# Rows written in place, values computed once, and routing from compares and max8, with six shared tiles ahead of the expert pairs

## The chip, the cores and the metric

The kernel runs on one core of a Trainium2 chip. The time is the device time of one execution in microseconds; the profiler's span runs from the first to the last instruction and is a little shorter. Engines: TensorE (PE, its weight loads PEld), VectorE (DVE), ScalarE (ACT), GpSimd (POOL) and SyncE (SP), which only issues DMAs here.

## The reference

Two parts in series on 2 x 512 tokens of width 256: gated linear attention with post-layernorm, then a mixture of experts with post-layernorm.

```
q, k, v = x @ Wq, x @ Wk, x @ Wv          # 16 heads of 16
gk = log_sigmoid(x @ Wg1 @ Wg2 + bg2) / 16
per chunk of 64 tokens, G = cumsum(gk):
    o = (Q exp(G) scale) @ S  +  tril(Qh @ Kh^T) @ V
    S = S * exp(glast) + (K exp(glast - G))^T @ V
o = rmsnorm per head(o) * silu(x @ Wgate);   x1 = layernorm(x + o @ Wo)

scores = softmax(x1 @ gate_w.T);  top 6 of 64 experts per token
each expert takes its first 64 tokens, in the order of tokens
routed = sum over choices of weight * down(silu(gate(x1)) * up(x1))
out = layernorm(x1 + routed + shared_mlp(x1))
```

## The kernel before

The 1024 tokens are NT = 8 tiles of 128. Each engine has its own program, written out by hand; engines meet through semaphores, and the order of calls in each engine's `tile_step(i, par)` is the order of its queue. A letter m, i or par in brackets is a tile, a step or a buffer parity. All is float32.

**The loop over tiles.** `run_tiles` walks steps i = -2 to 9. Step i works on several tiles at once: state, attention and output of tile i, projections and scores of tile i+1, low rank and gate of tile i+2, the output projection and first layernorm (giving x1) of tile i-1, and the routing of tile i-2. On TensorE a step is state(i), values(i+1), out_proj(i-1), queries_keys(i+1), attend and attend_state(i), count(i-2), t_x1(i-1) (transpose of x1), low_rank and output_gate(i+2), scores(i+1), decay_in(i+2), t_k(i+1), t_o(i), logits(i-1). All its products go through the helper at L447; t_x1 is L555, t_k L455, t_o L473. On VectorE causal (L966) copies the masked scores, queried_state (L999) and closing_state (L1008) pass the state on, log_sigmoid is L1013, decay L1017, decayed L1027 to L1033, post_sum to post_norm (L973 to L984) make x1, squares and gated (L953 to L961) the normalized output.

**Values.** `values` makes the 128 x 256 values twice over in the PSUM tile VO, in the layout that attention wants, with 8 matmuls of 64 rows (16 pieces in the trace). `ev_v` on ScalarE copies them into Vbd and Vz.

**Routing.** ScalarE copies logits to lg. VectorE takes the eight largest with max, their indices with max_index, turns them to float, builds a one-hot [128, 6, 64], sums it to sel, and after TensorE's `count` (a triangular matmul over sel and one over the earlier tiles' sum, into PX) multiplies the counts by the one-hot (pm) and reduces them to the six positions. `place_end` turns them into slot numbers expert * 64 + position, or beyond the end if an expert is full. The weights come from ScalarE's softmax.

**Rows.** x1 is written to one of two buffers x1s. ScalarE copies it to x1_all (keep_x1), later from there into rows[par] (fill_rows, which waits until the scatters of tile m-2 have landed), and copies x1T to x1T_all (keep_x1T). VectorE adds weights, indices and destinations. A row has 256 + 18 numbers. GpSimd's `dispatch(m)` (L416) sends tile m's rows with six indirect DMAs to `slot_rows` in DRAM.

**After the loop.** `run_shared` makes the shared MLP of tiles EARLY = 0 to 4, two of them begun in the last steps: gate and up on TensorE, silu on ScalarE (L905), sh_h on VectorE (L1088), down, and the addition to x1 (L1096). Then SP loads slot rows, and `run_pairs` walks 32 pairs of experts: transpose, gate and up, silu, transpose, down, weight, and one indirect DMA per pair (L438) into `choice_rows`. The pair looks its weight and its destination up in the row by comparing the expert's number. Then the shared tiles LATE = 5 to 7, and the combine: choice rows of a tile are loaded, halves are added on VectorE (L1189), three products and the base on TensorE, statistics (L1194) and norm (L1200) on VectorE. SP also loads the experts' weights, paced by semaphores of the loop and, later, of the pairs.

Of the kernel before, what the change touches and what calls it, by code (L numbers as in the profile page):

```python
# [14 lines left out]
P = 128  # L15
# [6 lines left out]
C = 64  # L22
# [8 lines left out]
ROW = HID + 3 * K  # L31
WCOL, ICOL, DCOL = HID, HID + K, HID + 2 * K
# [9 lines left out]
C_ID, C_BLK, C_TRI, C_ONE, C_CAUS, C_SCAN, C_EI, C_D, C_ECOL, C_PAR, C_EPS, C_END = np.cumsum(  # L42
    [0, P, P, P, P, C, KC * P, E, NT * K, NP, 2, 1]).tolist()


def constants():
# [5 lines left out]
    c[:, C_TRI:C_TRI + P] = p[:, None] < p[None, :]  # L52
    c[:, C_ONE:C_ONE + P] = 1.0
    c[:, C_CAUS:C_CAUS + C] = p[:, None] % C <= np.arange(C)[None, :]
# [45 lines left out]
def build(nc, consts, x, xT_in, Wq, Wk, Wv, Wg1, Wg2, Wgate, Wo, norm_w, gate_wT, sg_wT, su_wT, sd_wT, gup, down, out):  # L100
# [4 lines left out]
    with ExitStack() as ctx:  # L105
# [27 lines left out]
        eps_col = cst[:, C_EPS:C_EPS + 1]  # L133

# [45 lines left out]
        ysum = sb("ysum", [P, 1])  # L180
        nmean = sb("nmean", [P, 1])
        dev2 = sb("dev2", [P, HID])
        vsum = sb("vsum", [P, 1])
        v_ln = sb("v_ln", [P, 1])
        rstd = sb("rstd", [P, 1])
        x1s = [sb(f"x1s{b}", [P, HID]) for b in range(2)]
        x1T = sb("x1T", [P, KC, P])
        x1_all = sb("x1_all", [P, NT, HID])
        rows = [sb(f"rows{b}", [P, ROW]) for b in range(2)]
        idx_f = sb("idx_f", [P, K])  # L190
# [9 lines left out]
        oh = sb("oh", [P, K, E])  # L200
        sel = sb("sel", [P, E])
        sel_acc = sb("sel_acc", [P, E])
        pm = sb("pm", [P, K, E])
        pos = sb("pos", [P, K])
        over = sb("over", [P, K])
        slot_f = sb("slot_f", [P, K])
        slot_u = [sb(f"slot_u{b}", [P, K], U32) for b in range(2)]
# [14 lines left out]
        base = x1_all  # L222

        cin = [wgu_r[:, 2 * m:2 * m + 2, :, :].rearrange("p a b n -> p (a b n)") for m in range(NT)]
        half_sum = [x1T_all[:, b * K // 2:(b + 1) * K // 2, :].rearrange("p a n -> p (a n)") for b in range(2)]
# [10 lines left out]
        OG = VO  # L236
        XTb, GUb, DNb = (tA, tB), (QK, VO), (PX, X7)
# [8 lines left out]
        for n in ("ident cst xT0 xT w_low w_val w_gate w_qk w_out w_ffn nw xall fill zero pre prefilled wo_ready low1 "  # L246
                  "lowp low Vp V zp qk absd expd lnd gk Dc ex ab kh qh kbd khTp Kt sc am fc Pp T0 T1 U "
                  "og sq sigm qbd ms msl rs sgt on of oTp oT Wop y mv vs vl rst x1 x1Tp x1T x1c x1Tc lgp lg mx ix nmx es idx oh "
                  "sel wr cum acc pm pos sf slot xrow rec "
                  "xtp xt gu sig hid hTp hT dn ev wd dsel dest "  # L250
                  "sgp sil shh sdp base hsum csp bnf mvf vfl rsf res").split():
            s[n] = sem("s_" + n)
# [6 lines left out]
        EARLY = range(0, 5)  # L259
        LATE = range(5, NT)  # L260
# [6 lines left out]
        def run_tiles(body):  # L267

            for i in range(-2, NT + 2):
# [106 lines left out]
        def _(pool):  # L376
# [12 lines left out]
            pool.memset(sel_acc[:, :], 0.0).then_inc(s["pre"], 1)  # L389
            for b in range(B):  # L390
                pool.memset(Sst[:, b * (TPB + 1), :], 0.0).then_inc(s["pre"], 1)
            def fill_choice_rows():
# [17 lines left out]
            def dispatch(m, par):  # L410
                pool.wait_ge(s["xrow"], m + 1)
# [3 lines left out]
                for k in range(K):  # L415
                    pool.indirect_dma_start(slots, bass.IndirectOffsetOnAxis(ap=slot_u[par][:, k:k + 1], axis=0),  # L416
                                            rows[par][:, :], None, bounds_check=last_slot,
                                            oob_is_err=False).then_inc(d_scat[par], 16)

            def tile_step(i, par):  # L420
# [4 lines left out]
                if alive(i - 2, NT):  # L425
                    dispatch(i - 2, par)
            last_slot, last_part = pool.to_reg(E * CAP - 1), pool.to_reg(T * K - 1)
# [17 lines left out]
        def _(pe):  # L445
# [45 lines left out]
            def values(m, par):  # L491
# [4 lines left out]
                for a in range(2):  # L496
                    for c in range(KC):
                        tokens = xT[:, m, c, a * C:(a + 1) * C]
                        for h in range(2):
                            o, w = VO[h * C:(h + 1) * C, a * HID:(a + 1) * HID], wv[:, c, :]  # L500
                            if a != h:
                                o, w = (t.rearrange("p (u h d) -> p u h d", h=2, d=D)[:, :, h, :] for t in (o, w))
                            last = mm(o, tokens, w, c == 0, c == KC - 1)
# [36 lines left out]
            def state(m, par):  # L540
# [4 lines left out]
                if alive(m - 3, NT):  # L545
                    pe.wait_ge(s["pm"], m - 2)
# [5 lines left out]
            def t_x1(m, par):  # L552
                pe.wait_ge(s["x1"], m + 1)
                for c in range(KC):
                    last = pe.transpose(X7[:, c * P:(c + 1) * P], x1s[par][:, c * P:(c + 1) * P], ident)  # L555
                last.then_inc(s["x1Tp"], 1)

            def count(m, par):
                pe.wait_ge(s["sel"], m + 1)
                if alive(m - 1, NT):  # L560
                    pe.wait_ge(s["acc"], m)
                    pe.wait_ge(s["pm"], m)
                if alive(m + 2, NT):
                    pe.wait_ge(s["U"], 2 * m + 6)
                mm(PX[:, 0:E], tri, sel[:, :], True, False)
                mm(PX[:, 0:E], ones, sel_acc[:, :], False).then_inc(s["cum"], 1)
# [19 lines left out]
            def logits(m, par):  # L586
# [3 lines left out]
                if alive(m - 1, NT):  # L590
                    pe.wait_ge(s["lg"], m)
                for c in range(KC):
                    last = mm(X7[:, HID:HID + E], x1T[:, c, :], gwT[:, c, :], c == 0, c == KC - 1)
                last.then_inc(s["lgp"], 1)

            def shared_in(m, halves):
                par = m % 2
                if 0 in halves:
                    pe.wait_ge(s["x1Tc"], m + 1)
# [31 lines left out]
            def tile_step(i, par):  # L631
                now, nxt, prev = alive(i, NT), alive(i + 1, NT), alive(i - 1, NT)
                start, end = isinstance(i, int) and i == -1, isinstance(i, int) and i >= NT - 1
# [596 lines left out]
```

## Time and profile before

| | |
|---|---|
| median of 3 runs | 242.56 us (240.4 to 242.99) |
| the profiled execution | 242.73 us, span 240.9 us |
| TensorE busy | 215.1 us, 89% of the span |
| VectorE, ScalarE, GpSimd busy | 148.9, 130.6, 92.5 us |
| granted TensorE clock, mean | 0.964 |
| DMA | 55.08 MB, 229 GB/s over the span |

Busy time is a mean over stages with different limits, so the rows below go by stretches. A row of the timeline is start, duration, engine, line, operation, output and inputs, and in brackets the idle time ahead of it with what ended it. A matmul in float32 shows as more than one record, and records of neighbours overlap, so work is best read from start to start.

### The profile page before, as it was taken

Reading aid. Unit: us, or ns where it says so; the run is one execution under the profiler, and the core shown is the slowest. Engines: PE = TensorE matmul, PEld = TensorE weight load, DVE = VectorE, ACT = ScalarE, POOL = GpSimd, SP = SyncE. Lnnn points to the kernel's source line nnn. Section 1 sums busy time; section 2 is a strip of 40 time slices with the busy share of each in tenths; the row PEclk is TensorE's granted clock in tenths of the full one; section 3 lists DMA queues with packets and bytes.
Section 4 is the critical chain, followed back from the end, with each engine's and each line's share of the span. In section 5 each row is a group of like instructions: output and inputs, shape, how many; then the busy total and the mean of one; then the engine's idle time right before and its main releaser. Section 6 shows DMA issues by size and latency. Waiting matters only on the chain.

```text
span 240.9 us, 5239 instructions
## 1 busy us (share of the span) xinstructions
PE 215.1 (89%) x1616; PEld 162.3 (67%) x1616; DVE 148.9 (62%) x578; ACT 130.6 (54%) x395; POOL 92.5 (38%) x120
## 2 busy tenths in 40 slices
PE   3979999999999999989674997998979979897993
PEld 2857878787878887878563884554545546495772
DVE  0237584887879787989845334654555555425794
ACT  2476587787968697884536013555445444412221
POOL 9000006205446271726576750446344454520000
PEclk9999999999999999999976599999999999997999
DMA  5999999999995627211991007489999992239961
GB/s 167 364 353 247 244 182 261 371 417 420 332 300 162 232 95 222 92 46 62 278 302 35 10 1 186 114 244 324 331 321 309 345 332 87 90 107 423 420 251 65
DMA packets 26489, 55.08 MB, mean 229 GB/s; under 512 B 4069, under 2 KB 14043, under 8 KB 26338
## 3 DMA queue, kind: packets, MB, share of 16 engines
q1 hardware_dynamic: 21506, 39.80, 55.3%
q0 software_dynamic: 4960, 14.99, 16.8%
q8 instruction: 12, 0.20, 0.4%
q14 instruction: 11, 0.09, 0.1%
HBM read 34.25 MB, written 22.76 MB: 237 GB/s over the span
## 4 chain that ended last, share of the span: by engine, by line
PE 54%; DMA 19%; DVE 10%; POOL 6%; issue 5%; ACT 4%; SPq 1%; DVEq 0%; POOLq 0%; ACTq 0%
PE VO L447 13%; PE QK L447 10%; DMA choice_rows<-soft,dest 9%; PE tB L447 8%; PE SC L447 7%; POOL slot_rows L416 6%; PE PX L447 5%; DMA slot_rows<-rows,slot_u 4%; DMA wdn_r<-in_down 4%; PE tA L447 3%; DVE x1T_all L1189 3%; PE X L447 2%; DVE Sst L1200 2%; DVE bnf L1194 1%; DMA wg<-in_wg 1%
## 5 line engine op out<-in xcount | busy, mean ns | idle before, releaser
L416 POOL DMA_INDIRECT slot_rows<-rows,slot_u x48 | 48.0, 1000 | 43.1 <-ACT rows L734 27.1
L438 POOL DMA_INDIRECT choice_rows<-soft,dest x32 | 31.1, 972 | 39.2 <-DVE dest L1181 30.8
L447 PEld LDWEIGHTS QK<-xT,wgu_r 128*128 128x128 f32 x128 | 17.0, 209 | 0.8 <-issue 0.4
L447 PE MATMUL QK<-xT,wgu_r 128*128 128x128 f32 x128 | 17.5, 295 | 0.0
L447 PE MATMUL SC<-wgu_r,Kbd 128*128 128x256 f32 x64 | 15.3, 381 | 2.0 <-ACT wgu_r L734 1.4
L447 PE MATMUL QK<-wgu_r,Sst 128*64 128x192 f32 x128 | 13.9, 338 | 1.4 <-DMA wdn_r<-in_down 1.2
L447 PE MATMUL VO<-wdn_r,wgu_r 128*64 128x32 f32 x256 | 14.8, 224 | 0.0
L447 PEld LDWEIGHTS SC<-wgu_r,Kbd 128*128 128x128 f32 x64 | 12.0, 190 | 4.0 <-issue 2.5
L447 PEld LDWEIGHTS VO<-wdn_r,wgu_r 128*64 128x64 f32 x256 | 13.9, 138 | 1.2 <-issue 0.3
L447 PE MATMUL VO<-wgu_r,Sst 128*64 128x192 f32 x128 | 13.9, 338 | 0.5 <-ACT Sst L734 0.5
L966 DVE COPY_PREDICATED wgu_r<-cst,SC 128x1024 f32<-128x1024 int32 x8 | 10.4, 1304 | 6.4 <-PE SC L447 6.3
L734 ACT ACTIVATE wgu_r<-Qh 32x256 f32<-32x256 f32 x32 | 13.1, 411 | 1.7 <-DVE Qh L1029 1.4
L734 ACT ACTIVATE wdn_r<-VO 64x256 f32<-64x256 f32 x32 | 12.1, 378 | 2.0 <-PE VO L447 1.1
L447 PE MATMUL VO<-wgu_r,xT 128*64 128x256 f32 (+1 forms) x128 | 12.7, 337 | 0.0
L408 POOL TENSOR_TENSOR fc<-fa,fb 128x2 f32<-128x2 f32 x16 | 2.9, 206 | 24.4 <-ACT fb L801 24.4
L447 PE MATMUL PX<-wdn_r,Sst 96*64 96x256 f32 x64 | 10.0, 387 | 2.3 <-DVE Sst L1164 2.3
L1013 DVE SCALAR_TENSOR_TENSOR soft<-tB,soft 128x512 f32<-128x512 f32 x8 | 5.4, 680 | 10.4 <-ACT soft L779 10.4
L447 PEld LDWEIGHTS VO<-wgu_r,xT 128*64 128x64 f32 x128 | 8.9, 138 | 3.9 <-issue 2.5
L925 ACT ACTIVATE soft<-PX,wsel 128x256 f32<-128x256 f32 x16 | 7.6, 473 | 6.5 <-PE PX L447 6.5
L1175 DVE SCALAR_TENSOR_TENSOR junk<-late,cst 128x6 f32<-128x6 f32 x32 | 7.2, 224 | 6.2 <-DMA choice_rows<-soft,dest 5.2
L1168 DVE TENSOR_TENSOR Sst<-Sst,QK 128x96 f32<-128x96 f32 x16 | 4.1, 254 | 11.1 <-ACT Sst L919 11.1
L447 PE MATMUL X<-wdn_r,Sst 96*64 96x256 f32 x64 | 10.0, 389 | 1.0 <-DVE Sst L1164 0.9
(161 smaller groups left out, 531.7 us busy)
## 6 DMA issues: line engine op xcount, KB each, us to landing
wgu_r<-in_gup SPq DMA_DIRECT2D x32, 384.0 KB, 6.8
wdn_r<-in_down SPq DMA_DIRECT2D x32, 192.0 KB, 8.1
wgu_r<-choice_rows SPq DMA_DIRECT2D x8, 768.0 KB, 9.0
slot_rows<-filler SPq DMA_DIRECT2D x1, 4384.0 KB, 28.0
late<-slot_rows SPq DMA_DIRECT2D x32, 137.0 KB, 5.6
choice_rows<-zeros POOLq DMA_DIRECT2D x4, 768.0 KB, 12.1
choice_rows<-zeros POOLq DMA_DIRECT2D x2, 1536.0 KB, 13.1
late<-in_x SPq DMA_DIRECT2D x1, 1024.0 KB, 9.5
```

The costliest lines, as they stand in the source:

```text
L408: pool.tensor_tensor(fc[par][:, c, :], a, b, ALU.mult).then_inc(s["fc"], 1)
L416: pool.indirect_dma_start(slots, bass.IndirectOffsetOnAxis(ap=slot_u[par][:, k:k + 1], axis=0), rows[par][:, :], None, bounds_check=last_slot,
L438: pool.indirect_dma_start(parts, bass.IndirectOffsetOnAxis(ap=dest[q][:, :], axis=0), eo[q][:, :], None, bounds_check=last_part, oob_is_er ...
L447: return pe.matmul(o, a, b, start=start, stop=stop, skip_group_check=True)
L734: return act.activation(o, i, ACT.Copy)
L925: act.activation(eo[r][:, :], DNb[q][:, 0:HID], ACT.Copy, scale=wsel[:, r:r + 1]).then_inc(s["ev"], 1)
L966: dve.copy_predicated(Am[:, :, :, :], caus.unsqueeze(1).unsqueeze(1).to_broadcast([P, 4, 4, C]), SC[:, :, :].rearrange("p u (j t) -> p u j ...
L1013: dve.scalar_tensor_tensor(lsg[:, :], tB[:, :], 0.0, z_ln[:, :], ALU.min, ALU.subtract).then_inc(s["gk"], 1)
L1168: dve.tensor_tensor(hid[:, q, :], sg[:, q, :], GUb[q][:, I:2 * I], ALU.mult).then_inc(s["hid"], 1)
L1175: dve.scalar_tensor_tensor(junk[:, :], gx[:, r, ICOL:ICOL + K], ecol, gx[:, r, WCOL:WCOL + K], ALU.is_equal, ALU.mult, accum_out=wsel[:, r ...
L1189: dve.tensor_tensor(half_sum[m % 2][:, :], cin[m][:, 0:K // 2 * HID], cin[m][:, K // 2 * HID:K * HID], ALU.add)\
L1200: dve.tensor_scalar(res[m], CSb[m % 4][:, 0:HID], mvf[:, 0:1], rstdf[:, :], ALU.subtract, ALU.mult)\
```

## The change

- **Rows in place.** One tile rows[128, NT, ROW] holds all rows; x1 is normalized straight into it. x1s, x1_all, keep_x1, keep_x1T, fill_rows and their waits go; the transposed x1 is evacuated straight to x1T_all, which later holds the base too. Destinations are written once, at the start, by GpSimd. A row has 256 + 26 numbers.
- **Values once.** `values` is two plain matmuls; `ev_v` places the halves with six copies in place of four.
- **First layernorm** from bn_stats and bn_aggr on VectorE in place of an accumulated sum and ScalarE's square.
- **Routing** without a one-hot: sel comes from compares with the sixth largest logit (ties cut by index). The count matmul gives a value falling with the slot number, 8192 - slot, at the chosen experts and less elsewhere; a compare takes full experts out, and max8 gives the six. A pair finds its destination by comparing that value.
- **Order.** `choose` runs at the end of the step in which x1 was made, `count` and `give_places` in the next one (tile i-2), ahead of queries_keys on TensorE and of log_sigmoid on VectorE. Step 6 treats tile 5 wholly in itself, and step 8 tiles 6 and 7; step 9 is gone.
- **Shared tiles.** EARLY is 0 to 5, LATE 6 and 7.

```diff
-ROW = HID + 3 * K
+ROW = HID + 3 * K + 8
-    c[:, C_TRI:C_TRI + P] = p[:, None] < p[None, :]
+    c[:, C_TRI:C_TRI + P] = NOWHERE * (p[:, None] == p[None, :]) - 1.0 * (p[:, None] < p[None, :])
+    c[:, C_BOUND:C_BOUND + E] = NOWHERE - CAP * (np.arange(E) + 1)
+    c[0, C_ACC:C_ACC + E] = -CAP * np.arange(E)
...
-        EARLY = range(0, 5)
+        EARLY = range(0, 6)
-            for i in range(-2, NT + 2):
+            for i in range(-2, NT + 1):
...
 # TensorE
-                for a in range(2):
-                    for c in range(KC):
-                        ...
-                            last = mm(o, tokens, w, c == 0, c == KC - 1)
+                for c in range(KC):
+                    last = mm(VO[:, 0:HID], xT[:, m, c, :], wv[:, c, :], c == 0, c == KC - 1)
...
+                if i == NT - 2:
+                    out_proj(i - 1, 1 - par)
                 if nxt and not start:
                     values(i + 1, 1 - par)
-                if prev:
+                if prev and i != NT - 2:
                     out_proj(i - 1, 1 - par)
+                if alive(i - 2, NT) and i != NT - 1:
+                    count(i - 2, par)
+                if after:
+                    shared_in(0, range(1, SM))
                 if nxt:
                     queries_keys(i + 1, 1 - par)
...
+                if i == NT - 2:
+                    logits(i - 1, 1 - par)
                 if nxt and not start:
                     scores(i + 1, 1 - par)
+                if prev and i != NT - 2:
+                    logits(i - 1, 1 - par)
+                if last:
+                    shared_in(0, range(0, 1))
...
+                if i == NT - 2:
+                    count(i - 1, 1 - par)
+                if after:
+                    shared_in(1, range(1, SM))
+                    count(i - 1, 1 - par)
 # ScalarE
-                act.activation(dev2[:, :], y[:, :], ACT.Square, bias=nmean[:, :], accum_out=vsum[:, :]).then_inc(s["vs"], 1)
...
+                if i == NT - 2:
+                    gate_in(i, par)
+                    ev_x1(i - 1, 1 - par)
+                    spread_q(i + 1, 1 - par)
+                    ev_logits(i - 1, 1 - par)
+                    rms(i, par)
 # VectorE
+            def choose(m, par):
+                ... max, nmx, max_index, copy of the indices as before
+                dve.tensor_scalar(tied[:, :], eiota, rows[:, m, ICOL + K - 1:ICOL + K], None, ALU.is_le)
+                dve.scalar_tensor_tensor(tied[:, :], lg[:, :], mx8[:, K - 1:K], tied[:, :], ALU.is_equal, ALU.mult)
+                dve.scalar_tensor_tensor(sel[:, :], lg[:, :], mx8[:, K - 1:K], tied[:, :], ALU.is_gt, ALU.add)
+            def give_places(m, par):
+                dve.wait_ge(s["cum"], m + 1)
+                dve.tensor_tensor(room[:, :], CNT, bound, ALU.is_gt)
+                dve.tensor_tensor(sel_acc, sel_acc, sel[:, :], ALU.subtract)
+                dve.tensor_tensor(place[:, :], CNT, room[:, :], ALU.mult)
+                dve.max(rows[:, m, VCOL:VCOL + 8], place[:, :])
+                dve.tensor_scalar(slot_u[m][:, :], rows[:, m, VCOL:VCOL + K], -1.0, float(NOWHERE), ALU.mult, ALU.add)
+            def weigh(m, par):
+                ... reciprocal of the sum, weights into rows
...
-                    closing_state(i, par, 1)
+                if alive(i - 2, NT) and not last and not after:
+                    give_places(i - 2, par)
+                if i == NT - 2:
+                    post_stats(i - 1, 1 - par)
                 if nxt:
                     log_sigmoid(i + 1, 1 - par)
                     decay(i + 1, 1 - par)
+                if i == NT - 2:
+                    post_norm(i - 1, 1 - par)
+                if prev and i != NT - 2:
+                    post_stats(i - 1, 1 - par)
+                if after:
+                    give_places(i - 2, par)
+                    weigh(i - 2, par)
                 if nxt:
                     silu_gate(i + 1, 1 - par)
                     decayed(i + 1, 1 - par)
+                if prev and i != NT - 2:
+                    post_norm(i - 1, 1 - par)
+                if alive(i - 2, NT) and not last and not after:
+                    weigh(i - 2, par)
+                if now:
+                    squares(i, par)
+                if i == NT - 2:
+                    choose(i - 1, 1 - par)
                 if now:
                     gated(i, par)
                 if nxt:
                     causal(i + 1, 1 - par)
+                if prev and i != NT - 2:
+                    choose(i - 1, 1 - par)
+                if i == NT - 2:
+                    give_places(i - 1, 1 - par)
+                    weigh(i - 1, 1 - par)
+                if after:
+                    shared_hidden(0)
+                    give_places(i - 1, 1 - par)
+                    weigh(i - 1, 1 - par)
+                    shared_hidden(1)
```

## Rows read from the trace of the kernel before

**Rows 1.** Busy time by stage: loop, then tail (PE, PEld, DVE, ACT, POOL; clock).

```profile
43.00:96.00 53.00, 53.00 (x456) 43.90 (x455) 45.56 (x153) 43.20 (x136) 20.39 (x30) 1.00 0.81 285
...
121.00:139.00 18.00, 13.16 (x57) 11.62 (x58) 8.06 (x36) 6.39 (x20) 12.64 (x13) 0.62 0.37 107
```

**Rows 2.** Timeline of step 4, TensorE's products and one reader of a count.

```profile
83.99 1.13 PE L447 MATMUL PX<-wdn_r 128*128 128x256 f32 x4
85.06 1.57 PE L447 MATMUL VO<-wgu_r,xT 128*64 128x256 f32 x16
86.55 1.13 PE L447 MATMUL tA<-wo,oT 128*128 128x256 f32 x4
87.52 1.95 PE L447 MATMUL QK<-xT,wgu_r 128*128 128x128 f32 x16
...
91.64 0.43 PE L447 MATMUL PX<-sel,cst 128*128 128x64 f32 x2
92.02 0.26 PEld L555 LDWEIGHTS X<-cst,x1s 128*128 128x128 f32 x2
...
92.33 0.56 DVE L1063 TENSOR_TENSOR pm<-PX,oh 128x384 f32<-128x384 f32 x1 [0.61 <-PE PX L447]
```

**Rows 3.** Timeline, VectorE, from one masked copy to the next; choice; its 64-column sum.

```profile
82.62 1.31 DVE L966 COPY_PREDICATED wgu_r<-cst,SC 128x1024 f32<-128x1024 int32 x1 [0.36 <-PE SC L447]
...
90.06 0.41 DVE L1027 TENSOR_TENSOR wdn_r<-QK,EK 128x256 f32<-128x256 f32 x1
90.39 0.41 DVE L1029 SCALAR_TENSOR_TENSOR Qh<-QK,EQ 128x256 f32<-128x256 f32 x1
...
91.24 0.41 DVE L984 TENSOR_SCALAR x1s<-y,nmean,rstd 128x256 f32<-128x256 f32 x1
...
94.71 0.42 DVE L957 TENSOR_TENSOR on<-VO,rs 128x256 f32<-128x256 f32 x1 [0.28 <-ACT rs L744]
95.17 0.43 DVE L961 TENSOR_TENSOR of<-on,sgate 128x256 f32<-128x256 f32 x1
95.96 1.30 DVE L966 COPY_PREDICATED wgu_r<-cst,SC 128x1024 f32<-128x1024 int32 x1 [0.36 <-PE SC L447]
...
118.53 0.22 DVE L1039 MAX8 mx<-lg 128x8 f32<-128x64 f32 x1
...
119.38 0.56 DVE L1052 TENSOR_TENSOR oh<-cst,idx_f 128x384 f32<-128x384 f32 x1
...
L1065 DVE TENSOR_TENSOR sel_acc<-sel_acc,sel 128x64 f32<-128x64 f32 x8 | 1.8, 220 | 0.0
```

**Rows 4.** Timeline of GpSimd, first scatter of tile 6 and last of tile 7.

```profile
127.58 0.97 POOL L416 DMA_INDIRECT slot_rows<-rows,slot_u  x1 [1.54 <-DVE slot_u L1080]
...
141.63 0.97 POOL L416 DMA_INDIRECT slot_rows<-rows,slot_u  x1 [0.30 <-issue]
```

**Rows 5.** Timeline of the tail: row copy, shared tiles, first pair.

```profile
123.55 0.42 ACT L734 ACTIVATE rows<-x_all 128x256 f32<-128x256 f32 x1 [3.41 <-DMA slot_rows<-rows,slot_u]
...
131.53 0.42 DVE L1088 TENSOR_TENSOR sh_h<-sh_g,QK 96x256 f32<-96x256 f32 x1 [0.91 <-ACT sh_g L905]
...
138.50 0.60 PEld L447 LDWEIGHTS tB<-x1T_all,sgT 128*96 128x96 f32 x4
...
141.12 0.60 PEld L447 LDWEIGHTS QK<-x1T_all,sgT 128*96 128x96 f32 x4
...
145.99 0.44 PE L687 MATMUL tA<-cst,late 128*128 128x128 f32 x2 [0.70 <-DMA late<-slot_rows]
```

**Rows 6.** The combine: issue and landing of choice rows, first halves, first statistics.

```profile
214.39 4.08 SPq L366 DMA_DIRECT2D wgu_r<-choice_rows  x8
...
DMA to landing us min/median/max: 4.1/8.4/12.3
...
219.36 1.97 DVE L1189 TENSOR_TENSOR x1T_all<-wgu_r 128x768 f32<-128x768 f32 x2
...
224.06 0.43 DVE L1194 BATCH_NORM_STATS2 bnf<-SC 128x6 f32<-128x256 f32 x1 [2.73 <-PE SC L447]
```

More of the change, by code:

```diff
@@ L179, in build @@
         y = sb("y", [P, HID])
[L180 to L183, printed above, removed]
+        bny = sb("bny", [P, 6])
+        mvy = sb("mvy", [P, 2])
         v_ln = sb("v_ln", [P, 1])
         rstd = sb("rstd", [P, 1])
[L186 to L190, printed above, removed]
+        rows = sb("rows", [P, NT, ROW])
         x1T_all = sb("x1T_all", [P, NT, KC * P])
@@ L199, in build @@
         erec = sb("erec", [P, 1])
-        oh = sb("oh", [P, K, E])
+        tied = sb("tied", [P, E])
         sel = sb("sel", [P, E])
[L202 to L207, printed above, removed]
+        room = sb("room", [P, E])
+        place = sb("place", [P, E])
+        slot_u = [sb(f"slot_u{m}", [P, K], U32) for m in range(NT)]
         filler = sb("filler", [P, 2, ROW])
@@ L553, in t_x1 @@
                 pe.wait_ge(s["x1"], m + 1)
+                if alive(m - 1, NT):
+                    pe.wait_ge(s["v"], m)
                 for c in range(KC):
-                    last = pe.transpose(X7[:, c * P:(c + 1) * P], x1s[par][:, c * P:(c + 1) * P], ident)
+                    last = pe.transpose(X7[:, c * P:(c + 1) * P], rows[:, m, c * P:(c + 1) * P], ident)
                 last.then_inc(s["x1Tp"], 1)
@@ L844, in tile_step @@
                 now, nxt, prev = alive(i, NT), alive(i + 1, NT), alive(i - 1, NT)
-                last, end = isinstance(i, int) and i == NT - 1, isinstance(i, int) and i >= NT
-                if prev and not end:
+                start, last, after = i == -1, i == NT - 1, i == NT
+                if prev and not after:
                     ev_o(i - 1, 1 - par)
-                if alive(i - 2, NT) and not (end and i == NT):
-                    ev_logits(i - 2, par)
-                start = isinstance(i, int) and i == -1
                 if nxt:
@@ L1101, in tile_step @@
-                start, last, after, done = (isinstance(i, int) and i == n for n in (-1, NT - 1, NT, NT + 1))
+                start, last, after = i == -1, i == NT - 1, i == NT
                 if now:
                     queried_state(i, par, 0)
-                if late:
-                    top8(i - 2, par)
                 if now:
                     closing_state(i, par, 0)
-                if late:
-                    top8_index(i - 2, par)
-                if now:
                     queried_state(i, par, 1)
-                if late:
-                    index_as_float(i - 2, par)
```

263 lines of the change are left out of this document (93 added, 170 removed).

## The prediction

> **What bounds the kernel now.** I read the busy time by stage first, then the timeline of one middle step of the loop, engine by engine, then the tail and the combine. The reader should see four stages, each with its own limit.
>
> *The loop over token tiles* (to about 105 us). From 43 to 96 us TensorE is busy for all 53.00 us [rows 1], so it is the limit, and a step lasts 13.34 us: the masked copy of the scores starts at 82.62 and again at 95.96 [rows 3]. But VectorE works 45.56 us of the same 53.00, and one circle through it is nearly as long. From the masked copy at 82.62 it is at work until x1s is written, 91.24 + 0.41 = 91.65, that is 9.03 us. Only then can TensorE transpose x1 (weights at 92.02), and behind that transpose stand low rank, gate and scores, which end in the next masked copy 3.94 us later. The slack is 92.02 - 91.65 - 0.04 (a hand-over) = 0.33 us a step [rows 2, 3].
>
> *The tail* (105 to 146 us). GpSimd starts scatters (141.63 - 127.58) / 11 = 1.277 us apart; those of the last two tiles run without a stop from 127.58 [rows 4]. Ahead of them ScalarE's copy into the row buffer waited 3.41 us for an older scatter, and everything behind it on ScalarE stood. Beside the scatters TensorE makes five shared tiles, which begin with sh_h at 131.53. It goes on with the first pair at 145.99 after only 0.70 us of idleness, when the slot rows land [rows 5]. So two limits end almost level: scatters and shared tiles.
>
> *The 32 pairs* follow; of their instructions the change touches only one compare column. *The last three shared tiles and the combine* close the kernel; the sums of halves start at 219.36 [rows 6].
>
> **The change, part by part.**
>
> *Values once.* The 16 pieces of values take 86.55 - 85.06 = 1.49 us. Four pieces of 256 columns take 87.52 - 86.55 = 0.97 us in out_proj and 85.06 - 83.99 = 1.07 in the state [rows 2]; I take 1.0. So TensorE's step falls by some 0.45, to 12.9 us. The count is moved and costs what it did. ScalarE gets two more copies in V, each between nothing and a whole 256-column one (0.42 us [rows 5]); queries and keys, 1.95 us on TensorE, hide them [rows 2]; without that cover V would cost up to 0.8 us a step. The square and three copies that leave ScalarE gain nothing in the loop, where it is not the late one.
>
> *Routing on VectorE.* This is what moves x1. Two rows give the spacing: an operation that waits for the one ahead starts 0.46 us after it (on to of, 0.42 long), one that does not, 0.33 (Kh to Qh, 0.41 long) [rows 3]. So a waiting one starts 0.04 after the end, a free one 0.08 before it. From the masked copy to x1 I now count:
> - masked copy 1.21
> - choose up to its fourth link, as 118.53 to 119.38 shows: 0.85
> - its three new operations on 64 columns, in forms that the trace lacks: by the mean link of that stretch 0.21 each, by the 64-column sum (0.22 + 0.04) 0.26 each; I take 0.25, 0.25 and a free 0.14, as the sum has their size: 0.64
> - four state operations in a row, two of them pairs: 0.64 + 0.46 + 0.64 + 0.34 = 2.08
> - the wait for the count: TensorE begins it 1.37 + 1.07 + 1.0 + 0.97 = 4.41 us behind the masked copy, VectorE reads it 92.33 - 91.64 = 0.69 later, at 5.10, but is there at 4.78: 0.32 [rows 2]
> - give_places (five small ones): 0.90
> - log-sigmoid 0.72, scan 0.60
> - y 0.45, bn_stats 0.46 (0.43 long from PSUM in the combine [rows 6]), bn_aggr 0.10: 1.01
> - silu gate, Kh, Qh 0.33 each: 0.99; the two Kbd 0.52; x1 0.41
>
> Together 10.25 us in place of 9.03. The long operations that go (one-hot, its sum, pm, pos) do not outweigh that: pm and pos stood behind x1, outside this stretch, and the small steps of the old choice lay where VectorE was waiting for TensorE anyway. Choose and give_places now stand ahead of it as serial chains. The circle becomes 10.25 + 0.04 + 3.94 = 14.2 us, while TensorE alone would need 12.9. The loop then waits at the transpose of x1, and low rank, gate and scores stand queued behind it. This binds in steps 2 to 5 only, since steps 0 and 1 have no places to give; they gain 0.45 each, which puts the masked copy of step 5 at 95.96 - 0.9 + 4 x (14.2 - 13.34) = 98.5 us. If the new links cost the lower figure and the count is never late, the circle is 13.8 us, and it is 96.9.
>
> The Trainium skill (VectorE: DVE Perf Modes, "The DRAIN you can't avoid") says that a semaphore between chained VectorE operations costs nothing extra. The trace disagrees by 0.13 us a link (0.46 against 0.33). With some ten new links the rule would make the circle 1.3 us shorter, 12.9, and the loop would stay with TensorE.
>
> *Steps 6 to 8 up to the first sh_h.* Before: 131.53 - 95.96 = 35.57 us behind the masked copy of step 5. The stop of 3.41 us goes, and so do two ScalarE copies of 0.42 from the direct path. Against that, choose(5) stands ahead of gated(6) in step 6 (1.49), and x1T's evacuation ahead of spread_q (0.4). 35.57 - 3.41 - 0.84 + 1.49 + 0.4 = 33.2 us. The first sh_h comes at 98.5 + 33.2 = 131.7, hardly later than now [rows 3, 5].
>
> *Scatters.* No row buffer waits for an older scatter any more. Tile 6 started 131.53 - 127.58 = 3.95 us ahead of the first sh_h; freed of the stop it can be earlier, at most up to the end of tile 5's scatters; I take 5.4 ahead, 126.3. Eleven spacings of 1.277 and, as before, 145.99 - 141.63 = 4.36 us from the last scatter to its first reader: 144.7 us. A slot row grows by 3% (1096 to 1128 bytes); I take nothing for it, 1 us over all pairs at most. SP's weight loads that wait for y and the last og move with the loop; none is for an early pair.
>
> *Six early shared tiles.* A shared tile costs TensorE 141.12 - 138.50 = 2.62 us at the full clock [rows 5], and stands ahead of the first pair in its queue. Its cover would be the scatters, but five tiles already end level with them. TensorE was free at 145.99 - 0.70 = 145.3; now at 145.3 + 0.2 + 2.6 = 148.1, later than the slots at 144.7. The first pair starts 2.1 us later. At the end of the kernel one tile less: halves start at 219.36, and the first rows that they add were issued at 214.39 and landed no less than 4.1 us after, 218.5 [rows 6]. The gain lies between nothing (TensorE idles and has its low clock in the combine) and 0.86; I take 0.7.
>
> **Sum.** 240.9 + 2.1 - 0.7 = 242.3 us of span. The profiled execution took 242.73 us for its 240.9, so 1.8 more: 244.1 us. That execution stands 0.17 above the median of 242.56.
>
> **Rivals.**
>
> 1. *The loop stays with TensorE.* For it: the new operations are small, and the trace has none in just this form. The skill's rule leads here too. Against it: 0.33 us of slack, 1.2 us added. Then step 5 has its masked copy at 95.96 - 0.9 - 4 x 0.45 = 93.3, and all behind it is 5.2 us earlier than in my sum: TensorE free at 142.9, slots at 139.5. 240.9 - 3.1 - 0.7 + 1.8 = 238.9 us.
> 2. *TensorE keeps its full clock in the tail.* From 121 to 139 us the granted clock was 0.62 [rows 1], so for most of that time TensorE ran at the lower level, 1.2 GHz. One inner shared tile lies in it, ahead of 138.50; at half the clock it costs up to 2.62 us more [rows 5]. If the new tail spares this, the first pair comes some 2.4 us earlier: 241.7 us, and 236.5 with rival 1. Against it: choose, logits and silu still follow each other with TensorE idle between them.
> 3. *Slower still, by the low clock in the combine.* The first statistics waited 2.73 us for TensorE's products [rows 6]. With a shared tile fewer TensorE idles some 3 us ahead of them. If the low clock lasts for two tiles more, half of 2.73 is paid twice: 244.1 + 2.7 = 246.8 us. It decides once products take longer than VectorE's halves, about 1 us for a tile.
>
> **How the numbers follow.** My forecast 0.44 (242 to 246.5 by itself), rival 1 0.26, rival 2 0.12, rivals 1 and 2 together 0.08, rival 3 0.10. A difference of under about 1% can't be told from none here. Faster than 240.1 are rival 1 and the pair: 0.34. Slower than 245.0 are rival 3 and some third of my forecast: 0.25. Between them 0.41. The range, 237.5 to 247, leaves out the pair of rivals and the upper edge.
>
> **What would show it.** Right: masked copies of steps 2 to 5 at 14.2 us, TensorE waiting about 1.3 us at each transpose of x1; first sh_h 33 us behind the masked copy of step 5; no ScalarE wait for a scatter; slots landed some 3 us ahead of the first pair. Wrong: steps of 12.9 without that wait (rival 1), a granted clock near 1 from 121 to 139 (rival 2), first statistics later and products slow for several tiles (rival 3), or 64-column operations well under 0.2 us.

## The result, and the profile after

The changed kernel takes 243.74 us (median of 16 executions, 241.97 to 246.24); the kernel before, on the same chip, 242.48 us. The ratio is 1.006 [1.0034, 1.0086]: within 1%, slightly slower. The profiled execution took 243.11 us, its span is 241.3 us at a mean clock of 0.986. Executions of one kernel differ by up to 5% on one of the chips used here (the kernel before, 239.89 to 252.33 us), and the ratios leave the disturbed ones out, the medians do not.

| start of, us | before | after | difference | forecast |
|---|---|---|---|---|
| masked copy, step 5 | 95.96 | 98.46 | +2.5 | +2.5 |
| first sh_h | 131.53 | 131.36 | -0.2 | +0.2 |
| first pair | 145.99 | 145.43 | -0.6 | +2.1 |
| first halves | 219.36 | 218.55 | -0.8 | +1.4 |
| first statistics | 224.06 | 223.38 | -0.7 | |
| second statistics | 225.94 | 226.31 | +0.4 | |
| end of span | 240.9 | 241.3 | +0.4 | +1.4 |

Busy time by stage, which answers to [rows 1] (us of PE, PEld, DVE, ACT, POOL; then clock, DMA share, GB/s):

```profile
43.00:96.00 53.00, 46.95 (x387) 40.34 (x387) 42.74 (x142) 37.80 (x121) 20.79 (x31) 1.00 0.81 285
...
121.00:139.00 18.00, 14.13 (x106) 12.65 (x105) 10.22 (x43) 5.56 (x17) 12.63 (x14) 1.00 0.55 165
...
219.00:224.00 5.00, 4.44 (x11) 3.54 (x12) 2.05 (x5) 0.00 (x0) 0.00 (x0) 0.50 1.01 423
```

TensorE is no longer busy through the loop, it idles 6 of 53 us. In the tail its clock is now 1.00 where it was 0.62, and at the start of the combine it is 0.50. The list of waits of TensorE from 43 to 96 us (total, times, longest) names the loop's:

```profile
PE X L552 <- DVE rows L953: 5.0, 4, 1.4
```

Once a step TensorE waits for x1, which is now written into `rows`. The timeline of VectorE over that step answers to [rows 3], the two lines of TensorE to [rows 2]:

```profile
84.51 1.30 DVE L938 COPY_PREDICATED wgu_r<-cst,SC 128x1024 f32<-128x1024 int32 x1 [1.04 <-PE SC L450]
...
86.55 0.26 DVE L1014 TENSOR_SCALAR tied<-cst,rows 128x64 f32<-128x64 f32 x1
86.84 0.28 DVE L1016 SCALAR_TENSOR_TENSOR tied<-lg,mx,tied 128x64 f32<-128x64 f32 x1
87.17 0.28 DVE L1021 SCALAR_TENSOR_TENSOR sel<-lg,mx,tied 128x64 f32<-128x64 f32 x1
87.37 0.61 DVE L967 SCALAR_TENSOR_TENSOR Tst<-Sst,fc,cst 128x128 f32<-128x128 f32 x2
...
89.46 0.21 DVE L1026 TENSOR_TENSOR room<-X,cst 128x64 f32<-128x64 f32 x1
89.59 0.21 DVE L1027 TENSOR_TENSOR cst<-cst,sel 128x64 f32<-128x64 f32 x1
...
90.32 0.68 DVE L981 SCALAR_TENSOR_TENSOR soft<-tB,soft 128x512 f32<-128x512 f32 x1
...
94.13 0.41 DVE L953 TENSOR_SCALAR rows<-y,mvy,rstd 128x256 f32<-128x256 f32 x1
...
98.46 1.30 DVE L938 COPY_PREDICATED wgu_r<-cst,SC 128x1024 f32<-128x1024 int32 x1 [0.68 <-PE SC L450]
```

```profile
88.61 0.33 PE L450 MATMUL X<-sel,cst 128*128 128x64 f32 x2
...
94.59 0.44 PE L552 MATMUL X<-cst,rows 128*128 128x128 f32 x2 [1.35 <-DVE rows L953]
```

From the masked copy to the end of x1 are 94.54 - 84.51 = 10.03 us (forecast 10.25, before 9.03), with choice (86.55 to 87.37) and places (89.46 to 90.32) inside. The three-operand operations on 64 columns are in a row and dearer than assumed; the count, started at 88.61, was ready before VectorE came for it, so `room` shows no wait. The steps 2 to 5 take 13.96, 14.13, 14.43 and 13.95 us, 14.12 in the mean; before, it was 13.23 (12.92 for step 2, then 13.33 to 13.34). In step 4 the masked copy comes 4.23 us behind the transpose of x1 and not 3.87; every profile with the new routing has this longer step, and its cause stays open.

The timeline of the tail (scatters, shared tiles, first pair; [rows 4, 5]):

```profile
126.90 0.98 POOL L417 DMA_INDIRECT slot_rows<-rows,slot_u  x1 [1.70 <-DVE rows L1040]
...
131.36 0.42 DVE L1048 TENSOR_TENSOR sh_h<-sh_g,QK 96x256 f32<-96x256 f32 x1 [1.02 <-ACT sh_g L877]
...
141.06 0.98 POOL L417 DMA_INDIRECT slot_rows<-rows,slot_u  x1 [0.31 <-issue]
...
145.43 0.44 PE L686 MATMUL tA<-cst,late 128*128 128x128 f32 x2 [0.83 <-DMA late<-slot_rows]
```

Even with a sixth tile TensorE idles 0.83 us for the slots here. And the start of the combine ([rows 6]):

```profile
218.55 0.96 DVE L1142 TENSOR_TENSOR wdn_r<-wgu_r 128x768 f32<-128x768 f32 x1 [2.04 <-DMA wgu_r<-choice_rows]
...
219.56 2.93 PE L450 MATMUL SC<-wdn_r,cst 128*128 128x256 f32 x6 [3.51 <-DVE wdn_r L1142]
...
223.38 0.43 DVE L1147 BATCH_NORM_STATS2 bnf<-SC 128x6 f32<-128x256 f32 x1 [1.99 <-PE SC L450]
...
226.31 0.43 DVE L1147 BATCH_NORM_STATS2 bnf<-SC 128x6 f32<-128x256 f32 x1 [0.97 <-PE SC L450]
```

TensorE idled 3.51 us, then ran at its lower level (a mean of 0.50), and the second tile waited too. Before, the second statistics came 1.88 us behind the first; now it is 2.93.

### The profile page after: what moved, and what is told of

Same layout as the page of the kernel before. It is cut to its first block, busy times and chain, and to the rows that moved or that the text cites. A ratio compares the mean times of both kernels' runs of the same rounds, so it can differ in the third digit from the quotient of the medians.

```text
span 241.3 us, 4967 instructions
## 1 busy us (share of the span) xinstructions
PE 206.7 (86%) x1520; PEld 156.4 (65%) x1520; DVE 145.7 (60%) x561; ACT 122.0 (51%) x371; POOL 92.3 (38%) x120
## 4 chain that ended last, share of the span: by engine, by line
PE 33%; DVE 31%; DMA 16%; issue 8%; ACT 8%; POOL 2%; SPq 1%; DVEq 0%; POOLq 0%
PE SC L450 8%; DMA choice_rows<-soft,dest 7%; PE QK L450 5%; PE tB L450 5%; DMA wdn_r<-in_down 4%; PE VO L450 4%; PE PX L450 3%; DVE Tst L967 3%; DVE wdn_r L1142 2%; PE X L450 2%; POOL slot_rows L417 2%; DMA wgu_r<-choice_rows 2%; DVE soft L981 2%; DVE Dc L985 2%; DVE wgu_r L938 1%
## 5 line engine op out<-in xcount | busy, mean ns | idle before, releaser
L417 POOL DMA_INDIRECT slot_rows<-rows,slot_u x48 | 47.4, 987 | 26.2 <-issue 15.0
L733 ACT ACTIVATE wdn_r<-VO 64x128 f32<-64x128 f32 (+1 forms) x48 | 14.7, 307 | 1.2 <-PE VO L450 0.8
L905 ACT ACTIVATE vf_ln<-mvf,cst 128x1 f32<-128x1 f32 x8 | 2.4, 294 | 18.6 <-DVE mvf L1149 18.6
L450 PE MATMUL SC<-wdn_r,cst 128*128 128x256 f32 x24 | 8.8, 520 | 3.5 <-DVE wdn_r L1142 3.5
L450 PEld LDWEIGHTS QK<-wgu_r,Sst 128*64 128x64 f32 x128 | 8.0, 136 | 4.2 <-issue 1.8
## 6 DMA issues: line engine op xcount, KB each, us to landing
slot_rows<-filler SPq DMA_DIRECT2D x1, 4512.0 KB, 28.5
```

The costliest lines, as they stand in the source:

```text
L450: return pe.matmul(o, a, b, start=start, stop=stop, skip_group_check=True)
L733: return act.activation(o, i, ACT.Copy)
```

## Experiments

Each ratio is to the kernel before, on the same chip. There were three chips: the first for `again` to `before_values`, the second for `before_values_fill` to `before_early6`, the third for the rest. As the kernel before varies so much on them, two versions of the change that ran on one chip are also compared with each other.

**The change once more**, without an edit, as the base for the next ones.

> The changed kernel once more, for a second profile and for the clock of each of its executions. Theory (VectorE circle in the loop, masked copies of steps 2 to 5 some 14.1 us apart; tail set by whichever is later, scatters or shared tiles): the loop repeats to 0.3 us. The granted clock of the tail is what differs: in the profiled execution after the change it was 1.00 from 121 to 139 us, where it had been 0.62 before. If executions of this kernel differ in that, spans go with the mean clock: about 241 us at a mean clock near 0.986, about 242.5 at 0.972. Rival (the change of the median comes from something else, for instance slower pairs): spans differ without the clock. Time 243.5 us, ratio to before 1.003 to 1.008.

245.7 us, ratio 1.000 [0.9956, 1.0044]: under the 1.003 to 1.008 that were expected. Masked copies of steps 2 to 5 at a mean of 14.20 us. But the tail of this execution is another one (timeline):

```profile
133.34 0.42 DVE L1048 TENSOR_TENSOR sh_h<-sh_g,QK 96x256 f32<-96x256 f32 x1 [1.02 <-ACT sh_g L877]
...
134.86 0.41 DVE L1048 TENSOR_TENSOR sh_h<-sh_g,tB 96x256 f32<-96x256 f32 x1
...
138.74 0.42 DVE L1048 TENSOR_TENSOR sh_h<-sh_g,QK 96x256 f32<-96x256 f32 x1 [3.14 <-ACT sh_g L877]
...
148.08 0.39 PE L686 MATMUL tA<-cst,late 128*128 128x128 f32 x2
```

The third sh_h comes 3.88 us behind the second, where the profile above has 2.28; the granted clock from 121 to 139 us was 0.91, not 1.00. The first pair starts without a wait: now TensorE gates, 14.74 us behind the first sh_h instead of 14.07. So how much of the low clock falls into the tail differs between executions of one kernel, and with it which of the two limits is the later.

**Places given after x1.** Count on TensorE moves behind attention (and into another bank), the places on VectorE behind x1. The waits that guard the two banks are changed to suit and are not printed.

```diff
-        CNT = X7[:, HID + E:HID + 2 * E]
+        CNT = PX[:, 0:E]
@@ TensorE, tile_step
-                if alive(i - 2, NT) and i != NT - 1:
+                if after:
                     count(i - 2, par)
...
                     attend_state(i, par)
+                if alive(i - 2, NT) and i < NT - 1:
+                    count(i - 2, par)
@@ VectorE, tile_step
-                if alive(i - 2, NT) and not last and not after:
-                    give_places(i - 2, par)
...
                 if alive(i - 2, NT) and not last and not after:
+                    give_places(i - 2, par)
                     weigh(i - 2, par)
```

> One part moved: in the loop, count goes behind attend_state on TensorE and give_places behind the write of x1 on VectorE, with the counts in another PSUM bank so that nothing else waits. Theory (serial small operations ahead of x1 set the step): the stretch from masked copy to x1 loses 0.90 us of give_places and 0.3 us of waiting for the count, 10.3 to 9.1 us, so masked copies of steps 2 to 5 come 12.9 to 13.1 us apart in place of 14.1, that of step 5 at about 94 us in place of 98.5, TensorE without a wait at the transpose of x1. The tail then starts 4 us earlier and is limited by scatters and shared tiles; 239 to 240.5 us, ratio 0.985 to 0.992. Rival 1 (TensorE waits for something else, such as ScalarE's spreading of Q): steps stay at 14 us and the time at 243.5. Rival 2 (loop faster, but the tail gives it back): step 5 at 94 us and a time above 242.

239.88 us, ratio 0.977 [0.970, 0.9845], a larger gain than expected, and 2.4% less than `again` on the same chip. VectorE's timeline:

```profile
83.36 1.30 DVE L943 COPY_PREDICATED wgu_r<-cst,SC 128x1024 f32<-128x1024 int32 x1 [1.04 <-PE SC L450]
...
92.12 0.41 DVE L958 TENSOR_SCALAR rows<-y,mvy,rstd 128x256 f32<-128x256 f32 x1
92.44 0.22 DVE L1031 TENSOR_TENSOR room<-PX,cst 128x64 f32<-128x64 f32 x1
...
96.46 1.30 DVE L943 COPY_PREDICATED wgu_r<-cst,SC 128x1024 f32<-128x1024 int32 x1 [0.68 <-PE SC L450]
```

x1 ends 9.17 us behind the masked copy, 0.86 earlier than in the change: just the length of give_places (90.32 - 89.46). The step falls to (96.46 - 43.43) / 4 = 13.26 us, 0.94 less than in `again`. The first pair starts at 143.17, 4.9 us earlier: 3.8 from four steps, 0.7 from a tail at the full clock, the rest in small pieces. TensorE's wait at the transpose of x1, 1.1 to 1.7 us in every step of `again`, is now 0.64 and 0.35 us in two steps and under 0.2 us in the other two. This shows the circle as the loop's limit; at 9.17 + 3.93 = 13.10 us it still is about level with TensorE, so the steps did not reach the expected 12.9.

**Five early tiles in the change.** `EARLY = range(0, 5)`, `LATE = range(5, NT)`.

> The changed kernel with five shared tiles ahead of the pairs and three behind. Theory A (the sixth tile is not hidden, as predicted: 2.62 us of TensorE ahead of the first pair): where the tail's clock is low the first pair comes 2.6 us earlier; 242 us, ratio 0.998. Theory B (scatters end last, as in the profile after the change, where TensorE waited 0.83 us for the slots): the first pair does not move, and the late shared tile costs 0.5 to 0.9 us at the end; 244.2 us, ratio 1.007. A mix of clocks gives something between.

245.94 us, ratio 1.0056 [0.9991, 1.0121]. The first pair comes 148.53 - 134.50 = 14.03 us behind the first sh_h, after 1.73 us of waiting for slots; with six it was 14.74 and no wait. So the sixth tile costs TensorE 14.74 - 12.30 = 2.44 us, close to the 2.6 of the forecast, but 1.73 of it is covered: it costs 0.7 us at the first pair, not 2.1. One more thing went wrong in this execution, in step 2, which TensorE's timeline shows:

```profile
53.85 0.69 PE L552 MATMUL X<-cst,rows 128*128 128x128 f32 x2 [1.73 <-DVE rows L953]
...
55.43 1.90 PE L450 MATMUL tB<-wg,xT 128*128 128x256 f32 x4
```

The same stretch of `again`:

```profile
54.04 0.44 PE L552 MATMUL X<-cst,rows 128*128 128x128 f32 x2 [1.74 <-DVE rows L953]
...
54.95 1.13 PE L450 MATMUL tB<-wg,xT 128*128 128x256 f32 x4
```

The same wait of 1.7 us ends in both, but behind it TensorE has its lower level in one of them (granted clock from 53 to 60 us 0.76, in `again` 1.00): its gate takes 1.90 instead of 1.13 us, and the next masked copy comes 15.71 us behind the last one instead of 14.28. A loop in which TensorE waits is open to this too.

**Values once, alone, in the kernel before.**

```diff
-                for a in range(2):
-                    for c in range(KC):
...
-                            last = mm(o, tokens, w, c == 0, c == KC - 1)
+                for c in range(KC):
+                    last = mm(VO[:, 0:HID], xT[:, m, c, :], wv[:, c, :], c == 0, c == KC - 1)
```

and ScalarE's copies as in the change.

> The kernel before with one part of the change alone: values in two plain matmuls, and their six copies. Theory (before the change TensorE sets the step, with 0.33 us of slack to VectorE's circle): the step falls from 13.34 us by 0.33 to 0.45, masked copy of step 5 at about 93.5 us in place of 95.96, and the tail follows, 2 us earlier; ratio 0.990 to 0.995, 240 to 241 us. If the tail (the row buffer that waits for older scatters, GpSimd) gives it back: ratio 1.00 with the masked copy of step 5 early all the same.

247.39 us, ratio 1.0091 [0.9998, 1.0184], where a gain was expected. The steps 3 to 5 take 12.97 us, but step 2 takes 17.74. Its cause in the timelines of GpSimd and VectorE:

```profile
41.36 4.62 POOL L397 DMA_DIRECT2D choice_rows<-zeros  x6 [16.09 <-DMA slot_rows<-filler]
46.00 0.35 POOL L408 TENSOR_TENSOR fc<-fa,fb 128x2 f32<-128x2 f32 x2
```

```profile
46.39 0.61 DVE L995 SCALAR_TENSOR_TENSOR Tst<-Sst,fc,cst 128x128 f32<-128x128 f32 x2 [3.26 <-POOL fc L408]
```

GpSimd waits for the transfers that fill the slot rows, then issues six zero fills (0.77 us each) into its queue, and the state's coefficients `fc` of tile 2 stand behind them. In the kernel before the same rows lie at 38.46 and 43.10, just early enough. After the stop TensorE had its low clock as well (0.63 from 53 to 60 us).

**The same, with the zero fills a step later.**

```diff
-                if first(i):
+                if isinstance(i, int) and i == 1:
                     fill_choice_rows()
```

> before_values with GpSimd's six zero fills of choice_rows issued one step later, behind the coefficients of tile 2 (they stood ahead of them). In before_values the masked copy of step 2 came 17.7 us behind that of step 1, since VectorE waited 3.26 us for those coefficients while GpSimd waited for the prefill of slot_rows and then issued 4.6 us of fills. Theory (that queue order is the one-off stall, and TensorE sets the step otherwise): step 2 falls to 13 us, step 5 is reached at about 94 us, 4.5 us earlier than in before_values; ratio to before about 0.98 to 0.99. Rival (the stall is contention of the DMAs, whatever queue waits): step 2 stays above 15 us.

240.46 us, ratio 0.983 [0.9767, 0.9893]. The stop is gone; steps 2 to 5 take (95.18 - 43.73) / 4 = 12.86 us, the last three 12.97. That is not yet TensorE alone, which waits for x1 in each step:

```profile
91.31 0.44 PE L549 MATMUL X<-cst,x1s 128*128 128x128 f32 x2 [0.27 <-DVE x1s L980]
```

With values once, the circle of the kernel before is the limit, by the 0.33 us of slack that the prediction had read: 13.34 - 0.33 = 13.01. TensorE alone would need about 12.97 - 0.25 = 12.7 (an estimate from these waits), as the values take 85.40 - 84.53 = 0.87 us from start to start where they took 1.49. Together with the later fills, values once is worth 1.7% here (1.1 to 2.3% by the interval).

**The change with values twice**: the same edit reversed.

> The changed kernel with values computed twice again (16 pieces, four copies). Theory (VectorE's circle sets the steps 2 to 5, TensorE has over 1 us of room in each): masked copies stay 14.1 us apart, TensorE's wait at the transpose of x1 shrinks by about 0.45 us, to some 0.9; only steps 0 and 1 give back 0.9 us; within 0.5% of the changed kernel (ratio to before within 0.005 of run 'again'). Rival (TensorE sets the step after all): 14.5 us a step, 3 us slower.

249.81 us, ratio 1.0287 [1.0218, 1.0355]; the expectation, steps that stay at 14.1 us, failed. Steps take (103.08 - 43.55) / 4 = 14.88 us, 0.68 more than in `again`. TensorE's queue runs state, values, projection, count, and VectorE's `room` now does wait for the count:

```profile
63.86 0.39 PE L450 MATMUL X<-cst 128*128 128x64 f32 x2
...
64.29 0.23 DVE L1030 TENSOR_TENSOR room<-X,cst 128x64 f32<-128x64 f32 x1 [0.67 <-PE X L450]
```

`room` starts 5.88 us behind the masked copy (5.13 in the same step of the change), and its waits in the steps 3 to 5 are 0.67, 0.80 and 0.48 us. In step 2 it has no wait, but the state's coefficients `fc` hold VectorE up by 0.82 us ahead of it (the stop described above). Values lie in the circle through the count, though they are not VectorE's work. Without values once the rest of the change would cost almost 3%.

**The change with six products without use** ahead of the combine, whose results nobody reads.

```diff
+            for _ in range(6):
+                mm(tB[:, 0:HID], ident, xT[:, 0, :, :].rearrange("p c t -> p (c t)"), True)
             for m in range(NT):
                 pe.wait_ge(s["hsum"], m + 1)
```

> The changed kernel with six products of 256 columns into an unused PSUM bank put on TensorE's queue behind the last shared tile, in the idle time ahead of the combine (216.1 to 219.6 us in the profile after). Nothing reads them. Theory (TensorE enters the combine at the low level because it idled 3.5 us): the clock stays at 1.0 from 219 to 224 us where it was 0.50, the first statistics come 1.5 us earlier, and the kernel is 1.3 to 1.8 us faster than run 'again' in the same chip's terms. Rival (the low clock there has another cause, or the choice rows' landing sets the first statistics): no change, or 0.3 us slower by the added work.

245.1 us, ratio 1.0093 [1.0045, 1.0141]: no gain in the total, where 1.3 to 1.8 us were expected. Its combine did gain (timeline):

```profile
220.47 0.96 DVE L1144 TENSOR_TENSOR wdn_r<-wgu_r 128x768 f32<-128x768 f32 x1 [2.02 <-DMA wgu_r<-choice_rows]
...
221.49 1.56 PE L450 MATMUL SC<-wdn_r,cst 128*128 128x256 f32 x6 [0.90 <-DVE wdn_r L1144]
...
223.52 0.43 DVE L1149 BATCH_NORM_STATS2 bnf<-SC 128x6 f32<-128x256 f32 x1 [0.20 <-PE SC L450]
```

The products take 1.56 instead of 2.93 us at a granted clock of 1.00 from 219 to 224 us, and from the first halves to the end are 241.3 - 220.47 = 20.8 us instead of 22.75. But this profile also has the stop in step 2 (17.3 us, 1.61 of it for `fc`, then a clock of 0.76), far ahead of the edit; it puts the first pair 3.35 us later than in the profile after. Whether the other executions had it too is not known. The total therefore decides nothing; the stage does.

**Six early tiles alone, in the kernel before.**

> The kernel before with six shared tiles ahead of the pairs, the one part of the change alone. Theory (five tiles end level with the scatters, TensorE idle for 0.70 us ahead of the first pair; the clock of the tail is 0.62): the first pair comes 1.9 to 2.6 us later than in the kernel before, the end gives back 0.5 to 0.8; ratio 1.005 to 1.008. Where the tail's clock is high in an execution, TensorE would be free in time and the price is about 0.

244.22 us, ratio 1.0027 [0.9985, 1.0068]. The first pair comes 148.20 - 133.07 = 15.13 us behind the first sh_h (before: 14.46), without a wait for slots: 0.7 again, and not the 1.9 to 2.6 that were expected. At the end the second statistics come 2.48 us behind the first instead of 1.88. Neither a loss nor a gain that can be measured. And the stop in step 2 is here as well, in a loop that is that of the kernel before (step 2 takes 14.20 us and not 12.92):

```profile
46.39 0.61 DVE L999 SCALAR_TENSOR_TENSOR Tst<-Sst,fc,cst 128x128 f32<-128x128 f32 x2 [1.89 <-POOL fc L408]
```

So it is not peculiar to the changed kernel or to values once.

**Later zero fills, in the kernel before, in the change, and in the version with late places.**

> The kernel before with the zero fills of the choice rows put on GpSimd's queue one step later, nothing else. Theory (the one stall of the early loop comes from these six transfers standing ahead of the coefficients in GpSimd's queue, and strikes only where their start falls badly): the kernel before has no such stall in its profile, so nothing is to be gained: 0.995 to 1.002 of the time before, masked copies 13.3 us apart. Rival (the transfers slow something else in every execution, such as the weights behind them): 0.98 to 0.99.

> The whole change with the zero fills one step later. Against the kernel before with the same fills this is the change free of that stall. Theory (loop 0.75 us a step longer in steps 2 to 5, early values 0.45 a step shorter in two steps, tail nearly level, combine gives back what it gains): 1.003 to 1.01 of the time before, masked copies of steps 2 to 5 some 14.1 us apart. Rival (the stall was a part of the cost of the change in its own profile): under 0.995.

> The change with its places given after x1 is written, so that count, free places and lookup stand outside the circle from the masked copy to x1, and with the fills one step later. Theory (the circle alone made the loop slow): steps of about 13.2 us, 0.97 to 0.98 of the time before, as without the later fills. If the later fills are worth as much as in the kernel with values once (one stall of about 4 us), 0.96 to 0.97.

| | median, us | ratio | mean of steps 2 to 5 |
|---|---|---|---|
| kernel before | 245.12 | 1 | |
| before_fill | 243.78 | 1.005 [0.999, 1.011] | 13.23 |
| after_fill | 244.81 | 1.0141 [1.0083, 1.0199] | 14.17 |
| places_fill | 240.15 | 0.9931 [0.9875, 0.9988] | 13.21 |

The later fills give the kernel before nothing that can be measured. The change free of that stop is 0.9% above before_fill by the ratios (0.4% by the medians), so the stop was no part of its cost. Late places win again: 1.9% (by the ratios 2.1%) below after_fill, and below the kernel before by 0.7% by the ratio and 2% by the medians. The loops are as on the other chips, so the sizes of the totals against the kernel before are the less certain part here.

**Late places, later fills and the products without use together.**

> As the last one, plus six matrix products without use between the last shared tile and the combine, which keep TensorE at work while the choice rows travel. Theory (the combine's first products wait 2 us at the low clock; with the filler products 0.2 us): 1 to 1.8 us, or 0.4 to 0.7% under the last one. Rival (the low clock comes all the same, or the filler products delay the first true one): no difference or up to 1 us above.

239.76 us, ratio 0.9884 [0.9797, 0.9971]: faster than the kernel before, and than the change with later fills (1.0141). The lowest of its executions is 236.59. Whether the products without use added to it stays open; its interval and that of places_fill overlap. The profile tells why the expected 1 to 1.8 us needn't come (VectorE's timeline):

```profile
215.44 0.43 DVE L1153 BATCH_NORM_STATS2 bnf<-SC 128x6 f32<-128x256 f32 x1 [0.23 <-PE SC L450]
...
223.00 0.96 DVE L1148 TENSOR_TENSOR wdn_r<-wgu_r 128x768 f32<-128x768 f32 x1 [1.14 <-DMA wgu_r<-choice_rows]
```

The first statistics wait only 0.23 us, but VectorE waits later, at three tiles, for the choice rows to land: 1.14, 0.24 and 0.65 us. With TensorE at its full clock the transfers (429 GB/s from 214 to 219 us) give back a part of the gain.

## Why the prediction held, and which steps missed

The forecast was 244.1 us; 243.74 was measured, inside the range and within 1% of the kernel before. Its main cause stood: routing on VectorE made the circle through x1 longer than TensorE's work. But behind the loop two terms were off by 2.7 and 1.7 us in opposite directions, and that the total came so near is luck.

- **The circle.** 14.2 us forecast, 14.12 measured in the mean (10.03 + 3.92 = 13.95 in step 5), and 98.46 for the masked copy of step 5 against 98.5. Inside, the three new operations of choice took 0.29, 0.33 and 0.20 us from start to start, 0.82 instead of 0.64: they are 0.26 to 0.28 long, not 0.22. The wait for the count was nothing instead of 0.32, since TensorE reached it 4.10 us behind the masked copy, not 4.41: the four pieces of values, taken at 1.0 us, need 0.86, and state and projection 0.97 and 0.87. State, statistics, places and x1 were right to 0.04. `places_late` shows the circle by taking 0.86 out; `after_twice` shows that the wait for the count was near: one edit on TensorE's side brings it back at 0.48 to 0.80 us.
- **Rival 1** (the loop stays with TensorE) fell. It needed steps of 12.9; the steps of `before_values` and `before_values_fill` are near that (12.97), but there the circle of the kernel before sets them, and TensorE alone would need less, about 12.7. Rival 1 is also where the rule led that a semaphore costs nothing (the Trainium skill, VectorE: DVE Perf Modes, "The DRAIN you can't avoid"). The trace disagrees again: 86.84, 0.28 long, is followed at 87.17 by an operation that waits for it, 89.46, 0.21 long, at 89.59 by one that doesn't: 0.05 after the end, and 0.08 before it.
- **Up to the first sh_h.** 33.2 us behind the masked copy forecast, 32.9 measured. No wait of ScalarE for a scatter is left.
- **Scatters.** Tile 6 was taken 5.4 us ahead of the first sh_h; it was 4.46. With 1.287 us of spacing the slots came 14.07 us behind that sh_h, not 13.0.
- **Six early tiles: the step that failed.** I had TensorE free 16.4 us behind the first sh_h, by adding 2.6 to the 13.8 of before. That 13.8 held low clock. Measured are 13.24 (clock 1.00) and 14.74 (0.91), while the slots came at 14.07 and not at 13.0; with five tiles (`after_early5`) it was 12.30. So the sixth tile costs 0.7 us at the first pair when TensorE gates, and nothing in the profiled execution, in place of 2.1. Rival 2 is thus true of the profiled execution and half true of `again`; given 0.12 and 0.08, it was rated too low, because the tail's clock of the kernel before had been carried over to a changed tail. The low clock there was no chance of one execution: from 105 to 146 us the five profiles of the kernel before and its variants have 0.79 to 0.87, the nine of the change and its variants 0.92 to 1.00. Which part of the new tail keeps the clock up was not tested.
- **The end, the other term that failed.** 0.7 us of gain behind the first pair was forecast; 1.0 us was lost. The halves do start 0.8 earlier, but the first pair had started 0.6 earlier already, so the tile less ahead of them gained only 0.2, and the lead was gone by the second tile. That is rival 3 for one tile, at 1.05 us and not 2.7. In the seven profiles with six early tiles and no added products the second statistics come 1.89 to 2.93 us behind the first, 2.50 in the median; in the five with five early tiles it is 1.88 each time. `after_warm`, where the same gap is 2.05 at the full clock, shows that the clock is the main cause.
- **Not foreseen at all**: GpSimd's queue in step 2. The prediction walked past the zero fills, as they cost nothing in the profile before, where they ended 1 us ahead of need; in `before_early6` the same loop does stop for them.

So the total was near because the first pair was forecast 2.7 us too late (148.1, measured 145.43) and the end 1.7 us too cheap (-0.7, measured +1.0). In the profiled execution the tail gave back all that the loop had lost; in `again`, with its lower clock there, 0.7 us less.

## What to carry to other kernels

Work taken off a busy engine helps only if what replaces it stays outside the longest circle between two engines: count the circle operation by operation, with what each foreign queue puts ahead of the value waited for. Then move out of it all that nobody in it reads: five small operations and one product, put behind x1, made the change about 2% faster on two chips, which turned it into a gain over the kernel before (ratios 0.977 and 0.993). And where TensorE is left idle, price what follows at both clocks, and judge an edit by its stage before its total.

## What the runs showed of the hardware that was not expected

- After the same wait of 1.7 us in the same loop TensorE came back once at its full clock and once at the lower one (four gate products in 1.13 or 1.90 us). So the length of the wait alone does not settle which level comes back. The code has its part all the same: from 105 to 146 us the old tail had 0.79 to 0.87 in five profiles, the new one 0.92 to 1.00 in nine.
- Six DMA issues of GpSimd take 4.62 us of its queue. The transfers they wait for landed 28.0 and 28.5 us after issue in the profiles before and after, and 30.4 to 31.7 us in the twelve of the experiments; with the time at which the step before is over, that decides whether the work behind them is late. Whether the chip or the execution makes this difference stays open.
- Six products without use kept the clock at 1.00 through the wait for the choice rows (3.51 us of idleness without them, 0.90 with them) and nearly halved the time of the six products behind them (1.56 against 2.93 us).
- Operations on 128x64 took 0.21 (two tensors), 0.26 (a scalar) and 0.28 us (a scalar and a tensor).
